# Moving the norms' shift and score columns from VectorE to GpSimd in a graph-attention and expert kernel

**Profile.** How to read it: one execution, slowest core, us unless ns; L and a number is a source line. 1 busy time by engine, 2 the same in 40 slices (tenths; PEclk the granted TensorE clock), 3 DMA queues, 4 the chain that set the end, 5 groups by cost and what they waited for, 6 DMA issues and landing times. The chain is left out here.

```text
span 369.1 us, 5306 instructions; the slowest of 8 cores (361.6 to 369.1 us)
## 1 busy us (share of the span) xinstructions
PE 312.0 (85%) x1776; PEld 217.7 (59%) x1776; DVE 280.2 (76%) x766; ACT 215.1 (58%) x346; POOL 198.6 (54%) x299
## 2 busy tenths in 40 slices
PE   0255699989989688999979968899897899999996
PEld 0244588637648576764844857676383486354485
DVE  2888598897989988978697998896755957945521
ACT  1295559678475337679555533768834854854742
POOL 1370777288605756749860575677998744700000
PEclk9976699999999889999998988999999999999999
DMA  7899700221110000012311000300150000000101
GB/s 135 265 274 245 245 0 2 77 98 56 57 58 2 0 0 3 0 59 63 110 58 58 2 0 0 115 2 0 59 170 2 1 2 1 1 2 0 57 2 57
DMA packets 12843, 21.54 MB, mean 58 GB/s; under 512 B 1424, under 2 KB 9744, under 8 KB 12688
## 3 DMA queue, kind: packets, MB, share of 16 engines
q1 hardware_dynamic: 12816, 21.21, 19.4%
HBM read 20.15 MB, written 1.05 MB: 57 GB/s over the span
## 5 line engine op out<-in xcount | busy, mean ns | idle before, releaser
L1187 PE MATMUL agg<-X,prob 128*128 128x257 f32 x288 | 75.8, 419 | 4.0 <-ACT prob L937 3.8
L1187 PEld LDWEIGHTS agg<-X,prob 128*128 128x128 f32 x288 | 59.0, 212 | 16.6 <-ACT prob L937 7.5
L1251 PE MATMUL ff<-w2s,prob 128*128 128x256 f16 x576 | 65.0, 273 | 0.6 <-DVE prob L587 0.6
L1251 PEld LDWEIGHTS ff<-w2s,prob 128*128 128x128 f16 x576 | 56.0, 98 | 8.6 <-DVE prob L587 1.5
L324 POOL TENSOR_TENSOR prob<-prob,nbr_t 128x512 f32<-128x512 f32 x40 | 49.3, 1254 | 18.2 <-DVE prob L532 18.2
L1227 PE MATMUL work<-inT,w1s 128*128 128x512 f16 x192 | 47.6, 388 | 10.0 <-DVE prob L587 8.1
L937 ACT ACTIVATE prob<-prob,s 128x512 f32<-128x512 f32 x48 | 33.6, 716 | 30.7 <-POOL prob L324 28.2
L892 ACT ACTIVATE h<-h,shift,rstd 128x256 f32<-128x256 f32 x48 | 27.5, 595 | 40.6 <-DVE shift L456 40.4
L307 POOL TENSOR_TENSOR var_e<-mv,eps_row 128x1 f32<-128x1 f32 (+1 forms) x66 | 16.6, 251 | 57.6 <-DVE mv L572 21.1
L1227 PE MATMUL agg<-inT,w1s 128*128 128x512 f16 x192 | 44.5, 381 | 1.0 <-DVE prob L587 1.0
L308 POOL TENSOR_TENSOR rstd<-var_e,neg_half 128x1 f32<-128x1 f32 (+1 forms) x66 | 38.3, 580 | 5.2
(11 more groups left out here) (138 smaller groups left out, 561.7 us busy)
## 6 DMA issues: line engine op xcount, KB each, us to landing
chunk<-in_w SPq DMA_DIRECT2D x20, 512.0 KB, 3.7
prob<-in_adj SPq DMA_DIRECT2D x8, 512.0 KB, 11.4
row_s<-in_rows SPq DMA_DIRECT2D x1, 1536.0 KB, 21.3
X<-in_x SPq DMA_DIRECT2D x2, 512.0 KB, 7.7
nbr<-in_x SPq DMA_DIRECT2D x1, 1024.0 KB, 5.2
attn_row<-in_attn_rows SPq DMA_DIRECT2D x1, 512.0 KB, 5.5
out<-nbr_t SPq DMA_DIRECT2D x2, 256.0 KB, 2.2
out<-nbr_t SPq DMA_DIRECT2D x4, 128.0 KB, 1.9
```

Source lines behind the costliest of these rows:

```text
L1187: ins = pe.matmul(sum_bank[half][r][:, 0:D + 1], prob[:, 1 - half, t, r * P:(r + 1) * P], X[:, t, :], start=(t == 0 or bool(near) and t == ...
L1251: ins = pe.matmul(ff[r % 2][:, 0:D], hid[:, k, i, r * P:(r + 1) * P], w2s[:, slot, j, k], start=(k == 0 and i + j == 0), stop=(k == KH - 1 ...
```

**Old kernel.**

| | before |
|---|---|
| median of 3 runs | 370.59 us (369.72 to 371.37) |
| profiled execution, slowest core | 370.89 us |
| span of the profile (core 3) | 369.1 us |
| TensorE busy | 312.0 us (85%) |
| VectorE busy | 280.2 us (76%) |
| ScalarE busy | 215.1 us (58%) |
| GpSimd busy | 198.6 us (54%) |
| mean granted TensorE clock, core 3 | 0.953 |
| `shift` on VectorE | 52 instructions, 11.4 us busy, 19.4 us idle before them |
| `rstd` power on GpSimd | 66 instructions, 38.3 us busy |

**Computes.**

```python
# x: 8 x 1024 x 256, adj: 8 x 1024 x 1024
def gnn(x, adj, ...):
    mask = adj + eye(n) > 0
    for l in range(3):
        si, sj = x @ attn_w[l, :d], x @ attn_w[l, d:]
        s = leaky_relu(si[:, :, None] + sj[:, None, :] + attn_b[l], 0.2)
        attn = softmax(where(mask, s, -inf))
        h = layernorm(x + attn @ x, g1[l], beta1[l])
        ff = gelu(h @ W1[l] + b1[l]) @ W2[l] + b2[l]
        x = layernorm(h + ff, g2[l], beta2[l])
    return x

def ffn(x, ...):
    xa = (layernorm(x) * ln_g + ln_b) @ attn_w.T + attn_b + x
    h = gelu(xa @ fc1_w[e].T + fc1_b[e])          # e: the expert of the token's block
    y = h @ fc2_w[e].T + fc2_b[e]
    return gelu(y @ next_w.T + next_b)

x = x + gnn(layernorm(x), adj, ...)
out = x + ffn(layernorm(x), ...)
```

**Modification.** VectorE's `make_shift`, `first_shift`, `second_shift` and `front_shift` are gone. GpSimd makes the shift column itself behind each power that needs one, after a wait for its own power, and behind the second norm's power it first scales the two score columns. A new semaphore, `s_mid_ready`, tells GpSimd that VectorE's `s_mid` is there. For the second half's front norm no shift is made. In layer 2 the first statistics of the experts' norm are written behind the first inner tiles of half B, one tile later each, in place of ahead of them.

```diff
+            powers = [0] * (NORMS + 1)
             def power(kind, a, b, count):
...
                 pool.tensor_tensor(rstd[:, which, a:b], var_e[:, which, a:b], neg_half[:, a:b], ALU.pow)\
                     .then_inc(rstd_ready[kind], 1)
+                powers[kind] += 1
+
+            def make_shift(kind, t):
+
+                pool.wait_ge(rstd_ready[kind], powers[kind])
+                pool.tensor_scalar(shift[:, kind, t:t + 1], mv[:, kind, t, 0:1], rstd[:, kind, t:t + 1], -1.0, ALU.mult, ALU.mult)\
+                    .then_inc(shift_ready[kind], 1)
+
+            def first_power(u, r):
+                t = u % HALVES * UR + r
+                power(0, t, t + 1, u * UR + r + 1)
+                make_shift(0, t)
+
+            def second_power(u, r):
+
+                l, half = divmod(u, HALVES)
+                t = half * UR + r
+                power(1, t, t + 1, u * UR + r + 1)
+                if l + 1 < L:
+                    pool.wait_ge(s_mid_ready, u * UR + r + 1)
+                    pool.wait_ge(rstd_ready[1], powers[1])
+                    pool.tensor_scalar(s_ij[:, t], s_mid[:, t], rstd[:, 1, t:t + 1], None, ALU.mult).then_inc(s_ready, 1)
+                make_shift(1, t)
+
+            def front_power(f, r):
+                t = f * UR + r
+                power(3, t, t + 1, t + 1)
+                if f == 0:
+                    make_shift(3, t)
...
                 for r in range(UR):
-                    power(0, r, r + 1, A * UR + r + 1)
+                    first_power(A, r)
                 for r in range(UR):
-                    power(0, UR + r, UR + r + 1, B * UR + r + 1)
+                    first_power(B, r)
...
-                        for do, r in ((power, 0), (mask, 0), (power, 1), (affine, 0), (power, 2), (mask, 1), (power, 3), (mask, 2),
-                                      (affine, 1), (affine, 2), (mask, 3), (affine, 3)):
...
+                        for do, r in ((second_power, 0), (mask, 0), (second_power, 1), (affine, 0), (second_power, 2), (mask, 1),
+                                      (second_power, 3), (mask, 2), (affine, 1), (affine, 2), (mask, 3), (affine, 3)):
+                            do(u + 1 if do is mask else u, r)
...
-            def make_shift(kind, a, b):
-
-                which = kind % NORMS
-                dve.scalar_tensor_tensor(shift[:, which, a:b], mv[:, which, a:b, 0], -1.0, rstd[:, which, a:b], ALU.mult, ALU.mult)\
-                    .then_inc(shift_ready[kind], 1)
...
-                    step(dve.scalar_tensor_tensor(s_mid[:, t], neg_sum[:, l + 1], mv[:, 1, t, 0:1], s_raw[:, t], ALU.mult, ALU.add))
-
-            def second_shift(u, r):
-                l, half = divmod(u, HALVES)
-                t = half * UR + r
-                if l + 1 < L:
-                    need(steps[0])
-                dve.wait_ge(rstd_ready[1], u * UR + r + 1)
-                if l + 1 < L:
-                    dve.scalar_tensor_tensor(s_ij[:, t], s_mid[:, t], rstd[:, 1, t:t + 1], zero_row[:, 0:2], ALU.mult, ALU.add)\
-                        .then_inc(s_ready, 1)
-                make_shift(1, t, t + 1)
+                    dve.scalar_tensor_tensor(s_mid[:, t], neg_sum[:, l + 1], mv[:, 1, t, 0:1], s_raw[:, t], ALU.mult, ALU.add)\
+                        .then_inc(s_mid_ready, 1)
...
                 for r in range(UR):
                     second_sum(A, r)
-                    if r:
-                        second_shift(A, r - 1)
                     second_stats(A, r)
...
-                if l + 1 == L:
-                    front_stats(0, 0)
-                    front_stats(0, 1)
                 for k in range(KH):
                     hidden_low(B, k)
                     if l + 1 == L:
-                        if k < 6:
-                            (front_first, front_stats, front_first, front_stats, front_first, front_first)[k](0, (0, 2, 1, 3, 2, 3)[k])
-                        if k == 5:
-                            for r in range(UR - 1):
-                                front_shift(0, r)
+                        for do, r in (((front_stats, 0),), ((front_first, 0), (front_stats, 1)), ((front_first, 1), (front_stats, 2)),
+                                      ((front_first, 2), (front_stats, 3)), ((front_first, 3),), (), (), ())[k]:
+                            do(0, r)
                         continue
```

More of the change, by code:

```diff
@@ L173, in adj_ffn_kernel @@
         s_ready = sem("s_ready")
+        s_mid_ready = sem("s_mid_ready")
         s_done = sem("s_done")
@@ L392, in _ @@
                 for half in range(HALVES):
-                    u, t0 = HALVES * l + half, half * UR
+                    u = HALVES * l + half
                     if l < L - 1 and half:
-                        for do, r in ((power, 0), (mask, 0), (power, 1), (affine, 0), (power, 2), (mask, 1), (power, 3), (mask, 2),
-                                      (affine, 1), (affine, 2), (mask, 3), (affine, 3)):
[L398 to L401, removed]
+                        for do, r in ((second_power, 0), (mask, 0), (second_power, 1), (affine, 0), (second_power, 2), (mask, 1),
+                                      (second_power, 3), (mask, 2), (affine, 1), (affine, 2), (mask, 3), (affine, 3)):
+                            do(u + 1 if do is mask else u, r)
                     elif half == 0:
@@ L405, in _ @@
                             if r < UR:
-                                power(1, t0 + r, t0 + r + 1, u * UR + r + 1)
+                                second_power(u, r)
                             if r:
@@ L412, in _ @@
                             for kind, r in ((2, 1), (3, 0), (2, 2), (3, 1), (2, 3), (3, 2), (3, 3)):
-                                power(kind, r, r + 1, r + 1)
+                                if kind == 3:
+                                    front_power(0, r)
+                                else:
+                                    power(kind, r, r + 1, r + 1)
             for kind, r in ((1, 0), (1, 1), (0, 0), (1, 2), (0, 1), (2, 0), (1, 3), (0, 2), (2, 1), (3, 0), (0, 3), (3, 1),
@@ L418, in _ @@
                     affine(GNN - 1, r)
+                elif kind == 1:
+                    second_power(GNN - 1, r)
+                elif kind == 3:
+                    front_power(1, r)
                 else:
-                    power(kind, UR + r, UR + r + 1, (GNN - 1) * UR + r + 1 if kind == 1 else UR + r + 1)
+                    power(kind, UR + r, UR + r + 1, UR + r + 1)
         @block.vector
@@ L572, in first_sums @@
                     dve.bn_aggr(mv[:, 0, tile[r]], stats[:, 0, tile[r]]).then_inc(var_ready[0], 1)
[L574 to L577, removed]
             def turned_low(u, d):
@@ L645, in front_first @@
                 ask_rstd(3, t, h[:, t])
[L647 to L650, removed]
             def front_second(f, r):
@@ L780, in _ @@
                 first_sums(A, (2, 3))
-                for r in range(UR):
-                    first_shift(A, r)
                 if l == 0:
@@ L787, in _ @@
                     split_low(next(chunks))
-                first_shift(B, 0)
-                first_shift(B, 1)
                 if l == 0:
@@ L796, in _ @@
                     score_rows(1)
-                first_shift(B, 2)
-                first_shift(B, 3)
                 for k in range(KH):
@@ L814, in _ @@
                         split_low(next(chunks))
-                second_shift(A, UR - 1)
                 if l + 1 < L:
                     columns(l + 1, 0)
-                if l + 1 == L:
-                    front_stats(0, 0)
-                    front_stats(0, 1)
                 for k in range(KH):
@@ L835, in _ @@
                             guard_near(l + 1)
-                if l + 1 == L:
-                    front_shift(0, UR - 1)
                 if l + 1 < L:
@@ L841, in _ @@
                     second_sum(B, r)
-                    if r and l + 1 < L:
-                        second_shift(B, r - 1)
                     second_stats(B, r)
@@ L848, in _ @@
                         front_stats(1, 0)
-                    if l + 1 == L and r in (1, 2):
-                        second_shift(B, r - 1)
                     if l + 1 == L and r == 2:
                         attention_out(0)
-                        second_shift(B, r)
                 if l + 1 < L:
-                    second_shift(B, UR - 1)
                     columns(l + 1, 1)
             front_first(1, 0)
-            second_shift(GNN - 1, UR - 1)
             front_stats(1, 1)
```

**Effect.** New time over old: 1.0094, so slower.

The changed kernel takes 374.28 us (median of 7 runs), where the kernel before took 369.82 us in the same comparison: 1.0094 times its time, 95% interval 1.0067 to 1.0120. It is slower by 0.9%, about 3.5 us; the forecast was 3.5 us faster.

What follows compares the result with a forecast made beforehand. The prediction took VectorE, almost without a gap at the ends of layers 0 and 1, to hold up TensorE's score columns. Its terms, 3.2 + 0.6 - 0.3 = 3.5 us gained, gave 367.1 us, between 363.5 and 370.8.

Steps and rivals of the forecast that it cites:

- 0.6 us gained: Layer 2, first inner tile's low half: VectorE no longer stands between, though GpSimd is full; 0.6 us gained.
- 1.1 us late: Layer 2 on GpSimd: four more shifts start its second powers about 1.1 us later.
- The size of GpSimd's operations: Ends of layers 0 and 1: two small operations of about 0.2 us and a short wait, 0.5 us a tile.
- 3.2 us from four places in layers 0 and 1: Ends of both halves, layers 0 and 1: a third of VectorE's 2.5 us, 0.8 us each, 3.2 us gained.
- GpSimd as "full" in layer 2 only: GpSimd had some idle time at the ends of layers 0 and 1, taking 2.0 us more; full in layer 2.
- The last term: Behind the last feed-forward sum: GpSimd's longer queue costs about 0.3 us, where TensorE already waits 0.58 us.
- The way to the other side: GpSimd's small operations cost 0.4 us, or columns come late behind masks and affine parts: about 373 us; slower had chance 0.10.

**Why the prediction was wrong.**

**The main cause.** All of the net loss lies in layer 2's half B and the first expert: what is gained and lost ahead of them cancels. Up to half B's first inner tile the two kernels are level within 0.1 us; from there to the first expert's fifth inner tile the changed one takes 39.39 us in place of 34.63 us, 4.36 of these 4.76 us between the first and the fifth inner tile. Two things do that, and each alone costs more than half of it. The new order of the experts' front steps puts two steps behind each of the second to fourth inner tile, so VectorE's round for one tile takes 2.55 us (2.29 us without any wait for a power) where TensorE needs 1.46 us; the order alone, in the kernel before, cost 3.43 us between the first and the fifth inner tile and made it 0.62% slower. And GpSimd's queue is longer by the shifts, so its powers there come 1.6 to 2.7 us later, counted from half A's first inner tile. In the kernel before, the first power of the experts' norm ended at 287.02 us and VectorE took it up at 287.11 us without a wait, so there was nothing to spare. With the order put back the changed kernel lost 2.69 us between the first and the fifth inner tile and was still 0.82% slower; the first round among the inner tiles then took 4.15 us, 2.09 of them VectorE's wait for that power. Together the two cost less than their sum (4.36 us against 3.43 and 2.69). How the device time divides between them stays open, as the intervals of 0.62, 0.82 and 0.94% overlap. With the old order TensorE's granted clock also fell, to 0.50 to 0.61 on four of eight cores in this stretch, and cost them 1.2 to 2.3 us up to the end; that is likely to be part of the 0.82%.

**The step that failed first: in layer 2 the sum left the new order out.** The prediction saw that TensorE waited 2.96 us for the first low half, behind shifts and front statistics, and counted 0.6 us gained by taking them away. Taking the two front statistics away did help: with the order alone the first low half came 1.06 us earlier. Taking the shifts away did not: with both changes it came 0.12 us later, as the powers it hangs on were later. The prediction counted these powers as 1.1 us late; the first of them was 2.1 us late, the fourth 2.3 us. And the front steps had to go somewhere, and the diff showed where: two behind each of the second to fourth inner tile, in place of one. Their price was never added, and half B's inner tiles lost 4.36 us. One inner tile's VectorE work with two steps is 0.66 + 0.41 + 0.43 + 0.18 + 0.40 + 0.18 us, 2.26 us, against 1.46 us of TensorE. These three rounds took 1.12, 1.57 and 1.13 us in the kernel before, and 2.25, 2.55 and 2.55 us with the order alone: 3.5 us more.

**The size of GpSimd's operations.** The prediction estimated 0.2 us each with a short wait, 0.5 us a tile. Measured were 0.30 us for the score column behind 0.17 us of waiting for the power, and 0.26 us for the shift: 0.7 us a tile in layers 0 and 1. The Trainium skill, GPSIMD Engine Reference, section "3.1 Elementwise — side-by-side cycle accounting", puts the start of a VectorE instruction at about 156 ns and names two software hops for one of GpSimd, where VectorE has one. This case's traces agree that a one-element operation is dearer on GpSimd: the shift took 153 ns on VectorE and 264 ns on GpSimd.

**3.2 us from four places in layers 0 and 1, the largest term, which did not come.** The argument was that VectorE's queue, shorter by 2.5 us at the end of each half, would pass on a third of it. Measured from the half's last second sum to its last score column, the four places became longer, not shorter: 3.28 to 3.84 us, 3.41 to 4.68, 3.28 to 5.77 and 3.41 to 4.68 us. VectorE did come to its sums sooner, by up to 2.35 us; counted from the last inner tile ahead of them, the score columns were still 0.41, 0.78, 0.14 and 0.81 us later than before. VectorE waited 11.1 us in these four places for GpSimd's score columns:

```profile
DVE s L498 <- POOL s_ij L334: 11.1, 4, 3.9
```

The 2.5 us that were gained lie elsewhere, at layer 0's first norm, where VectorE no longer stands at a power before the next half's sums; the shifts alone gave them too (2.64 us). They were given back in layers 0 and 1. That these layers came out level is two changes that cancel, and not the forecast gain.

**GpSimd as "full" in layer 2 only.** The prediction took GpSimd for an engine with idle time in layers 0 and 1. Taking the epsilon addition (0.19 to 0.28 us) off each of GpSimd's powers made the kernel before 12.8 us faster, 3.5%: every layer gained, so the small operations of the norms were on the way that sets the end in each of them. (The edit shortens GpSimd's queue and each norm's own way at once; which of the two counts stays open.) That the page shows GpSimd busy for 54% of the span said nothing on this. Moving work to such an engine had to be priced as an addition to that way, and the relief of VectorE as the uncertain part.

**Halves of the move.** With the score columns alone on GpSimd the kernel was 0.78% slower, all of it (3.9 us) in layers 0 and 1: VectorE waits for the powers as long as before (23.2 us against 23.0 us), now for the shift, and GpSimd's queue grows. With both columns moved these layers are level within 0.4 us. The shifts alone made it 0.74% slower; they are level in layers 0 and 1 too, and lose 2.25 and 0.82 us in the two stages of the experts' norm.

**The last term had the right sign.** Behind the last feed-forward sum 0.3 us were forecast as lost, where TensorE already waited 0.58 us for the first expert's first low half. That wait became 1.24 us, 0.66 us more, and the first expert's rounds between the first and the fifth low half became 0.82 us longer; the stage before them became 0.43 us shorter. The way to the other side that the prediction named, small operations of 0.4 us on GpSimd and columns that come late behind masks and affine parts, with 373 us as the time, describes what happened on GpSimd: a shift or a score column with its wait takes 0.35 to 0.47 us, and with these moved but the order left as it was the kernel was 0.82% slower. The prediction held any slower time for unlikely (0.10). This way did not hold the new order's cost, and that 373 us is near the measured time is in part luck.

**What to carry to other kernels.**

When steps are moved from ahead of a pipelined loop into it, add up what the engine then does in one round and compare it with the round of the engine that waits: here 2.26 us against 1.46 us. Before moving small operations to another engine, ask what waits for that engine's result now; a busy share of 54% hid that one addition of 0.25 us less at each of its 66 powers was worth 12.8 us. Where a wait of the matrix engine grows, look at its granted clock on every core and not at the middle one alone: here, with the front steps in their old order, half of the cores lost 1.2 to 2.3 us to it. And an engine is freed of the wait for a result only when everything that needs the result leaves its queue.

**What the runs showed of the hardware.**

GpSimd's power on one column takes 0.55 us in the median, up to 1.4 us; each further small operation in its chain 0.19 to 0.30 us in the median plus 0.07 to 0.17 us of waiting for its own semaphore. These are small beside a mask of 1.15 us, but there are 66 powers.

TensorE's granted clock in layer 2's half B was lower where its stops were longer, but not on every core. With the moved columns and the old order TensorE stood still for 3.0 to 3.1 us and then again for 1.4 to 2.7 us for the first two low halves; the granted clock was 0.50 to 0.61 between the first and the fifth low half on four cores, 0.79 on one and 1.00 on three. With the new order alone TensorE's stops there were 1.89, 0.35, 0.78 and 1.08 us, and the clock was 1.00 on all eight.

Small VectorE operations stretch while GpSimd works on a larger one. At the end of layer 1 in the changed kernel, VectorE's operation on 128x4 elements at 218.23 (0.22 us in the median) took 1.13 us and ended at 219.36, and GpSimd's mask ran from 218.19 to 219.35. In the kernel before a score column was held in the same way: it ended at 216.50, and GpSimd's mask that had begun at 215.34 at 216.49.

```profile
215.47 1.03 DVE L631 SCALAR_TENSOR_TENSOR s_ij<-s_mid,rstd,zero_row 128x2 f32<-128x2 f32 x1 [0.18 <-POOL rstd L308]
```

The Trainium skill, GPSIMD Engine Reference, section "1. Specifications", says that the two engines share their SBUF interfaces and contend where a VectorE instruction has two SBUF inputs; the rows fit that. So part of the 470 ns that a score column cost on VectorE was GpSimd's work, and the move did not save all of it: shifts and score columns took 19.6 us on VectorE, and its other instructions, summed as the median of the cores, grew from 305.7 to 308.4 us when they were gone.
